# A graph network's prologue: 101-row tables loaded as 96 and 5 rows, the normalisation moved in front of the index work, the first table stored ahead of the flag

## What was changed

Tables with `NIT` = 101 rows (`prep_i`, `prep_si`, the store to `code_d`) are moved as rows 0 to 95 and rows 96 to 100. The load of x goes to ScalarE's queue, ahead of its weights. The tables by column (`prep_dt`, `prep_ci`) come last on SyncE's queue and get a semaphore of their own. The zero stores and the first table store stand ahead of the tile bases, before the flag. On VectorE the clears and the normalisation stand in front of the index work, and the codes in front of the index maxima. The 14 loads of `root_all` move from ScalarE's queue to GpSimd's, and the waits for them move from before the flag to where the root matrix is placed in `fast()`. The general path, which does not run here, gets the waits that match; that part of the diff is left out.

```diff
@@ -20,6 +20,7 @@
 HT = HQ * QT
 S = 8
 NIT = -(-E // (U * QE))
+NB = NIT // 16 * 16
 NQ = NIT * U
 NT = NQ * QT
 NH = NQ // HQ
...
@@ -373,11 +374,19 @@
         @block.sync
         def _(sp):
 
-            sp.dma_start(prep_i[:, :], dst_i).then_inc(s_edge, 16)
-            sp.dma_start(prep_dt[:, :], dst_t).then_inc(s_edge, 16)
-            sp.dma_start(xs[:, :, :], x_p).then_inc(s_x, 16)
-            sp.dma_start(prep_si[:, :], src_r).then_inc(s_edge, 16)
-            sp.dma_start(prep_ci[:, :], src_c).then_inc(s_edge, 16)
+            for rows_of in (slice(0, NB), slice(NB, NIT)):
+                sp.dma_start(prep_i[rows_of, :], dst_i[rows_of, :]).then_inc(s_edge, 16)
+            for rows_of in (slice(0, NB), slice(NB, NIT)):
+                sp.dma_start(prep_si[rows_of, :], src_r[rows_of, :]).then_inc(s_edge, 16)
+            sp.dma_start(prep_dt[:, :], dst_t).then_inc(s_cols, 16)
+            sp.dma_start(prep_ci[:, :], src_c).then_inc(s_cols, 16)
+
+            sp.wait_ge(s_zsrc, 1)
+            for m in range(B):
+                sp.dma_start(sums_rows(0, m, NROW), zero[:, :]).then_inc(s_put[m], 16)
+            for seg in range(NS):
+                sp.wait_ge(s_nodes, seg + 1)
+                sp.dma_start(table_p[:, columns(seg), :], nodes[:, columns(seg), :]).then_inc(s_tab, 16)
 
             sp.wait_ge(s_base, 1)
             sp.dma_start(base_d.rearrange("(p t) -> p t", p=NIT), prep_t[:, 0, :]).then_inc(s_bstored, 16)
...
@@ -391,13 +400,10 @@
                              ).then_inc(s_bfull, 16)
 
             sp.wait_ge(s_codes, 1)
-            sp.dma_start(code_d[0:NIT, :], prep_sc[:, :]).then_inc(s_cstored, 16)
+            for rows_of in (slice(0, NB), slice(NB, NIT)):
+                sp.dma_start(code_d[rows_of, :], prep_sc[rows_of, :]).then_inc(s_cstored, 16)
             sp.dma_start(code_d[NIT:NIT + 2, :], prep_sc[0:2, :]).then_inc(s_cstored, 16)
-            sp.wait_ge(s_cstored, 32)
-
-            sp.wait_ge(s_zsrc, 1)
-            for m in range(B):
-                sp.dma_start(sums_rows(0, m, NROW), zero[:, :]).then_inc(s_put[m], 16)
+            sp.wait_ge(s_cstored, 48)
 
             def zeros(layer):
                 for m in range(B):
...
@@ -488,7 +494,6 @@
                     load_at6(h, h)
                 for k in range(2):
                     load_code(k, 0)
-                store_table(0)
                 zeros(1)
                 sp.wait_ge(s_pick[0], 1)
                 load_code(0, 1)
...
@@ -625,6 +630,12 @@
             pool.wait_ge(s_ident0, 3)
             pool.affine_select(out=maskb[:, :], in_=maskb[:, :], compare_op=ALU.is_ge, fill=0.0,
                                base=R - 1, pattern=[[0, HQ], [R, QT], [0, S]], channel_multiplier=-1).then_inc(s_const, 1)
+            pool.wait_ge(s_clear, 1)
+            for c in range(JC):
+                pool.dma_start(root_all[c * F:(c + 1) * F, :, c * F:(c + 1) * F],
+                               root_W.rearrange("d i o -> i d o")).then_inc(s_mixw, 16)
+                pool.dma_start(root_all[JB:JB + 1, :, c * F:(c + 1) * F],
+                               root_b.rearrange("(a d) f -> a d f", a=1)).then_inc(s_mixw, 16)
 
             def fast():
                 pool.wait_ge(s_ones, 1)
...
@@ -714,6 +725,7 @@
 
         @block.scalar
         def _(act):
+            act.dma_start(xs[:, :, :], x_p).then_inc(s_x, 16)
             act.dma_start(b1[:, :], kb1.rearrange("(k a) -> k a", a=1)).then_inc(s_wt, 16)
             act.dma_start(b2t[:, :], kb2.rearrange("(a k) -> a k", a=1).to_broadcast([P, KD])).then_inc(s_wt, 16)
             for k in range(HQ):
...
@@ -723,13 +735,6 @@
             act.dma_start(wmp[:, :, :].rearrange("k i o -> k (i o)"), Wmp).then_inc(s_wt, 16)
             act.dma_start(kb3p[:, :], kb3s).then_inc(s_wt, 16)
             act.dma_start(outb[:, :], bias.rearrange("(a f) -> a f", a=1).to_broadcast([P, F])).then_inc(s_wt, 16)
-            act.wait_ge(s_clear, 1)
-            for c in range(JC):
-                act.dma_start(root_all[c * F:(c + 1) * F, :, c * F:(c + 1) * F],
-                              root_W.rearrange("d i o -> i d o")).then_inc(s_mixw, 16)
-                act.dma_start(root_all[JB:JB + 1, :, c * F:(c + 1) * F],
-                              root_b.rearrange("(a d) f -> a d f", a=1)).then_inc(s_mixw, 16)
-            act.wait_ge(s_wt, 16 * 11)
 
             def deviation(count):
 
...
@@ -743,6 +748,7 @@
                                          ACT.Gelu_apprx_tanh).then_inc(s_nodes, 1)
 
             deviation(1)
+            act.wait_ge(s_wt, 16 * 11)
 
             def fast():
 
...
@@ -920,7 +926,6 @@
         def _(pe):
             pe.wait_ge(s_wt, 16 * 11)
             pe.wait_ge(s_const, 6)
-            pe.wait_ge(s_mixw, 16 * 2 * JC)
 
             pe.wait_ge(s_relt, 1)
             for h in range(LH):
...
@@ -1237,22 +1242,38 @@
 
             dve.memset(prep_far[:, :], float(FAR))
             dve.memset(prep_bad[:, :], 0.0)
+            dve.memset(zero[:, :], 0.0).then_inc(s_zsrc, 1)
+            dve.memset(nodeT[:, :, :], 1.0)
+
+            dve.wait_ge(s_x, 16)
+            norm(1)
+            for seg in range(NS):
+                nc.vector.tensor_scalar(nodes[:, columns(seg), :], nodes[:, columns(seg), :], 0.0, None,
+                                        ALU.max).then_inc(s_nodes, 1)
 
             dve.wait_ge(s_edge, 64)
             link(nc.vector.tensor_copy(prep_f[:, :, :].rearrange("n t e -> n (t e)"), prep_i[:, :]))
             link(nc.vector.tensor_reduce(prep_t[:, 0, :], prep_f[:, :, :], axis=AX.X, op=ALU.min))
             nc.vector.tensor_reduce(prep_h[:, 0, :], prep_t[:, 0, :].rearrange("n (h t) -> n h t", h=LH),
                                     axis=AX.X, op=ALU.min).then_inc(s_base, 1)
-            dve.memset(zero[:, :], 0.0).then_inc(s_zsrc, 1)
-            dve.memset(nodeT[:, :, :], 1.0)
+
+            def split(n, a, b, div):
+
+                link(nc.vector.tensor_scalar(a, n, 1.0 / div, 0.5 / div - 0.5, ALU.mult, ALU.add))
+                link(nc.vector.tensor_scalar(a, a, MAGIC, None, ALU.add))
+                link(nc.vector.tensor_scalar(a, a, MAGIC, None, ALU.subtract))
+                link(nc.vector.tensor_scalar(b, a, float(-div), None, ALU.mult))
+                link(nc.vector.tensor_tensor(b, b, n, ALU.add))
+
+            link(nc.vector.tensor_copy(prep_sf[:, 0, :], prep_si[:, :]))
+            split(prep_sf[:, 0, :], prep_sf[:, 1, :], prep_sf[:, 2, :], J)
+            split(prep_sf[:, 2, :], prep_sf[:, 3, :], prep_sf[:, 4, :], BG)
+            link(nc.vector.tensor_scalar(prep_sf[:, 5, :], prep_sf[:, 3, :], float(P), None, ALU.mult))
+            nc.vector.tensor_tensor(prep_sc[:, :], prep_sf[:, 5, :], prep_sf[:, 1, :], ALU.add).then_inc(s_codes, 1)
+
             link(nc.vector.tensor_reduce(prep_t[:, 1, :], prep_f[:, :, :], axis=AX.X, op=ALU.max))
+            dve.wait_ge(s_cols, 32)
             link(nc.vector.tensor_copy(prep_df[:, :], prep_dt[:, :]))
-
-            dve.wait_ge(s_x, 16)
-            norm(1)
-            for seg in range(NS):
-                nc.vector.tensor_scalar(nodes[:, columns(seg), :], nodes[:, columns(seg), :], 0.0, None,
-                                        ALU.max).then_inc(s_nodes, 1)
 
             dve.wait_ge(s_const, 6)
             link(nc.vector.tensor_reduce(prep_h[:, 1, :], prep_t[:, 1, :].rearrange("n (h t) -> n h t", h=LH),
...
@@ -1271,40 +1292,26 @@
             link(nc.vector.tensor_scalar(prep_h[:, 4, :], prep_h[:, 4, :], float(WN), None, ALU.is_ge))
 
             dve.wait_ge(s_bfull, 16 * (2 + B))
-            nc.vector.tensor_tensor(rel[:, :], prep_df[:, :], rel[:, :], ALU.subtract)
-            nc.vector.tensor_copy(base_i[0:1, :], prep_hb[0:1, :])
             link(nc.vector.tensor_tensor(prep_h[:, 3, :], prep_h[:, 1, :], prep_h[:, 3, :], ALU.is_ge))
             link(nc.vector.tensor_tensor(prep_h[:, 2, :], prep_h[:, 1, :], prep_h[:, 2, :], ALU.is_gt))
             link(nc.vector.tensor_tensor(prep_h[:, 4, :], prep_h[:, 4, :], prep_h[:, 3, :], ALU.add))
             link(nc.vector.tensor_tensor(prep_h[:, 4, :], prep_h[:, 4, :], prep_h[:, 2, :], ALU.add))
             link(nc.vector.tensor_reduce(prep_h[:, 7, 1:2], prep_h[:, 4, :], axis=AX.X, op=ALU.add))
             nc.vector.tensor_reduce(prep_bad[0:NIT, 0:1], prep_h[:, 7, :], axis=AX.X, op=ALU.add).then_inc(s_fit, 1)
+            nc.vector.tensor_tensor(rel[:, :], prep_df[:, :], rel[:, :], ALU.subtract)
+            nc.vector.tensor_copy(base_i[0:1, :], prep_hb[0:1, :])
 
             link(nc.vector.tensor_tensor(sel[:, :], ident[:, 0:R], ident[:, O32:O32 + R], ALU.add))
             for j in range(2, 4):
                 link(nc.vector.tensor_tensor(sel[:, :], sel[:, :], ident[:, j * O32:j * O32 + R], ALU.add))
-            dve.wait_ge(s_fitsum, 1)
-            link(nc.vector.tensor_copy(relS[:, :].rearrange("p (n h) -> p h n", h=LH),
```

(40 more changed lines are left out.)

## The program it belongs to

```python
def reference(x, src, dst, edge_attr_6, edge_attr_8, ...):
    # 12500 nodes x 16 features, 412500 edges sorted by dst
    h = jnp.maximum(_layernorm(x), 0.0)
    w = (gelu(gelu(edge_attr_6 @ kW1 + kb1) @ kW2 + kb2) @ kW3 + kb3).reshape(-1, 16, 16)
    for i in range(4):
        msg = jnp.einsum('ei,eio->eo', h[src], w)
        agg = segment_sum(msg, dst) * inv_deg
        h = gelu(agg + h @ root_W[i] + root_b[i])
    x = x + h
    h = jnp.maximum(_layernorm(x), 0.0)
    msg = jnp.einsum('ea,aoi,ei->eo', edge_attr_8, weight_matrix, h[src])
    return x + relu(segment_sum(msg, dst) + bias)
```

## Where the time went without the edit

| quantity | value |
|---|---|
| median of 3 | 16603.95 us (16582.31 to 16608.27) |
| profiled execution, its time | 16610.02 us |
| profiled execution, its span | 16608.2 us |
| TensorE (PE) busy | 15394.5 us (93%) |
| GpSimd (POOL) busy | 12227.3 us (74%) |
| VectorE (DVE) busy | 8831.9 us (53%) |
| ScalarE (ACT) busy | 3756.1 us (23%) |
| mean DMA rate over the span | 69 GB/s |

### One profiled run, no edit

How to read it: one execution, slowest core, us unless ns; L and a number is a source line. 1 busy time by engine, 2 the same in 40 slices (tenths; PEclk the granted TensorE clock), 3 DMA queues, 4 the chain that set the end, 5 groups by cost and what they waited for, 6 DMA issues and landing times.

```text
span 16608.2 us, 459753 instructions
## 1 busy us (share of the span) xinstructions
PE 15394.5 (93%) x161382; PEld 13561.5 (82%) x161382; DVE 8831.9 (53%) x20888; ACT 3756.1 (23%) x8730; POOL 12227.3 (74%) x12538
## 2 busy tenths in 40 slices
PE   6999999999999999989999998999999989999898
PEld 4777777777888888888888888888888877777776
DVE  4444444445555555555555555555555555555555
ACT  2434444432111111111111111111111111111111
POOL 4777777776777777777777777777777767777777
PEclk9999999999999999999999999999999999999999
DMA  2222222223333333333333333333333311111111
GB/s 73 69 69 69 70 69 69 69 69 81 84 85 84 85 85 85 85 88 85 84 85 84 85 85 88 84 85 85 85 85 85 85 32 20 19 19 19 20 20 25
DMA packets 1305408, 1141.11 MB, mean 69 GB/s; under 512 B 536016, under 2 KB 879529, under 8 KB 1304989
## 3 DMA queue, kind: packets, MB, share of 16 engines
q1 hardware_dynamic: 903106, 1036.38, 22.3%
q0 software_dynamic: 400768, 103.40, 8.4%
q10 hardware_dynamic: 1472, 0.47, 0.0%
HBM read 905.90 MB, written 233.11 MB: 69 GB/s over the span
## 4 chain that ended last, share of the span: by engine, by line
PE 40%; POOL 26%; issue 13%; DMA 13%; DVE 5%; another core or an unknown queue 1%; ACT 0%; DVEq 0%; POOLq 0%; SPq 0%; ACTq 0%
POOL xj L641 26%; PE pm L976 12%; DMA xj<-table,idxh 12%; PE pz L1053 9%; PE ph L1053 6%; PE ph L955 4%; PE ph L948 4%; DVE xb L1383 3%; PE px L964 2%; PE phalf L991 1%; DMA idxh<-in_src_h 1%; PE phalf L998 1%; DVE zm L1448 0%; DVE z L1367 0%
## 5 line engine op out<-in xcount | busy, mean ns | idle before, releaser
L641 POOL DMA_INDIRECT xj<-table,idxh x12524 | 12224.8, 976 | 4350.2 <-issue 3981.4
L1383 DVE TENSOR_TENSOR xb<-xj,hot 128x512 f32<-128x512 f32 x4040 | 2813.8, 696 | 5566.9 <-DMA xj<-table,idxh 5421.4
L772 ACT COPY mom<-pm 128x512 f32<-128x512 f32 (+1 forms) x4040 | 2355.2, 583 | 10734.6 <-PE pm L976 10678.9
L1053 PE MATMUL pz<-pieces,pick 128*128 128x224 bf16 x42420 | 4456.4, 261 | 0.0
L1053 PEld LDWEIGHTS pz<-pieces,pick 128*128 128x128 bf16 x42420 | 4030.0, 100 | 434.8 <-issue 410.4
L976 PE MATMUL pm<-xb,h2e 128*128 128x128 f32 x25856 | 3658.8, 285 | 634.2 <-DVE xb L1383 625.9
L976 PEld LDWEIGHTS pm<-xb,h2e 128*128 128x128 f32 x25856 | 3152.2, 192 | 1135.7 <-DVE xb L1383 963.4
L1053 PE MATMUL ph<-pieces,pick 128*128 128x224 bf16 x33936 | 3580.0, 262 | 75.5 <-DVE pieces L1427 75.5
L1053 PEld LDWEIGHTS ph<-pieces,pick 128*128 128x128 bf16 x33936 | 3253.1, 100 | 209.2 <-issue 181.6
L1433 DVE TENSOR_SCALAR pick<-code,jbase 128x512 bf16<-128x512 f16 x6377 | 1987.7, 381 | 2.5 <-DMA code<-code_d 2.5
L1367 DVE TENSOR_TENSOR z<-ph,b2t 128x512 f32<-128x512 f32 x809 | 558.2, 690 | 1907.3 <-PE ph L955 1903.9
(11 more groups left out here) (119 smaller groups left out, 5789.4 us busy)
## 6 DMA issues: line engine op xcount, KB each, us to landing
h2e<-h_d SPq DMA_DIRECT2D x2428, 256.0 KB
h_d<-h2e SPq DMA_DIRECT2D x812, 256.0 KB, 2.1
xj<-table,idxh POOLq DMA_INDIRECT x12524
code<-code_d SPq DMA_DIRECT2D x912, 128.0 KB
idxh<-in_src_h SPq DMA_DIRECT2D x1012, 8.0 KB
sums_d<-sums SPq DMA_DIRECT2D x1010, 6.4 KB
at6h<-in_attr6h SPq DMA_DIRECT2D x816, 12.0 KB
at8h<-in_attr8h SPq DMA_DIRECT2D x204, 64.0 KB
```

The source lines that it names most:

```text
L641: pool.indirect_dma_start(xj[:, u, k, 0:F], None, table[:, :], bass.IndirectOffsetOnAxis(ap=idxh[:, u // HQ, u % HQ * QT + k:u % HQ * QT + ...
L772: nc.scalar.copy(mom[0:rowsn, u // HQ, u % HQ * QT:(u % HQ + 1) * QT, :, :].rearrange("p t i s -> p (t i s)"), pm[u % 2][0:rowsn, :]).then ...
L1053: last = nc.tensor.matmul(pzk[k][t // 2][:, t % 2 * ZW:(t % 2 + 1) * ZW], pick[:, k, j, t * P:(t + 1) * P], pieces[:, j, c, :], start=j == ...
L1383: nc.vector.tensor_tensor(xb[:, u % 4, :, :, :], xj[:, u, :, 0:F].unsqueeze(3).to_broadcast([P, QT, F, S]), hot[:, u, :, :].unsqueeze(2).t ...
```

## Forecast, written ahead of the run

It took the kernel as bound by its five edge passes, left alone, with the change in the serial prologue: 83 us to the flag and 7 us behind it, together 90 us, passed on whole, likeliest 16515 us, range 16485 to 16545.

## Measured

The edit hardly moved the run time (-0.45%).

The kernel after takes 16525.91 us (median of 5, 16523.79 to 16544.56) against 16607.98 us before (median of 5, 16582.31 to 16617.26). The ratio is 0.9955, 95% interval 0.9942 to 0.9968: 0.45% faster. The profiled execution of after has a span of 16524.1 us against 16608.2 us, 84.1 us shorter.

A forecast was written before the change was run, and what follows sets the result against it.

The forecast's parts named there:

- one term mis-sized: Behind the flag: with the table stored early, VectorE's own chain sets the first spread, at about 15 us; 7 us less.
- The main cause: Prologue loads: 101 rows read as going through one engine; in 96 and 5 rows they should spread.
- 2.8 MB at 249 GB/s: Prologue: x, the first index table and the source table load in about 11 us; normalisation can start near 12 us.
- the flag at 64 to 68 us: End of the prologue: flag ready at about 64 to 68 us instead of 149.2, 83 us less.
- The 14 root loads on GpSimd's queue: Prologue, GpSimd's queue: the root weights have 60 us and cost nothing.
- The forecast's other side: Five passes: another phase, gathers further ahead, losing 0.25 us a trip, would end at about 16640 us; chance of slower 0.02.

## Review

### Why the prediction was right, with one term mis-sized

**The main cause.** The kernel became 82 us faster (16607.98 to 16525.91 us, ratio 0.9955, interval 0.9942 to 0.9968) because two index tables of 101 rows, 2.1 MB, no longer go through one of the 16 DMA engines. Between 40 and 60 us the trace of before shows a DMA share of 0.06, one sixteenth, and 27 GB/s, while VectorE waits 92.8 us for its first input. With the two tables and the store of the codes cut into 96 and 5 rows and nothing else changed, all loads of indices and x were in by 23.3 us: that kernel took 16547.14 us and had its flag at 78.65 us instead of 149.19. With the tables cut as 97 and 4 rows and all else as in the kernel after, VectorE idled 60.4 us at the same 0.06 and 27 GB/s, the flag came at 124.42 us instead of 67.27, and the kernel took 16578.23 us. Those two changes leave no room for a cause in the number of transfers or in the order alone. By the kernel's time the cut alone gave 61 us of the 82 (ratio 0.9963, interval 0.9950 to 0.9975); the passes began 73.4 us sooner with it, and the difference lies within what the passes vary by.

The Trainium skill states the rule (DMA: Bandwidth & Descriptors, the section on why a DMA increments its semaphore by 16 and not by 1): a transfer uses the largest number of engines up to 16 that divides the size of the slowest dimension (not counting those of size 1) on both of its sides. By that rule 101 and 97 rows, both prime, get one engine, 96 rows get 16 and 5 rows get 5. The traces agree, with 27 GB/s and a share of 0.06 for 101 and for 97 rows; what the 5 rows got cannot be read from them.

**The slow load held up others.** The forecast took 2.8 MB at 249 GB/s and let the normalisation begin at 12 us; it began at 15.7 us, as the DMA engines moved 196 GB/s on the mean until then and other tables' bytes among them. Before, x (128 rows) had needed 56.2 us from its issue to landing on the same queue behind the first two tables, one of them of 101 rows. After, it needed 14.9 us. With the cut alone it stood on the old queue behind the same tables and needed 17.3 us, so what had held it was the 101-row load and not the shared queue as such. With 97 and 4 rows and x on a queue of its own it needed 11.5 us: beside the slow load its own queue did keep it free. That it found the other engines nearly idle there is the likely reason for the shorter time, but was not tried.

**The work between loads and flag.** The forecast put the flag at 64 to 68 us, and it came at 67.3. That hit is partly luck: its terms (start at 12 us, 51.4 us of VectorE work less 2 us of clears, 2 to 3 us of waits) add up to 63.4 to 64.4 us, the rest of the range has no term, and the late start of the normalisation, 3.7 us, fell into it. From VectorE's first instruction on data to the flag's end it is 51.7 us now and 55.5 us before. Of the 3.8 us, 3.6 are found: the two clears (1.5 and 0.5 us), 0.3 us of idle time at them, and 1.3 us of ScalarE's table load, which now runs while x is in flight (7.77 us) and not in the middle of the normalisation (117.11 us). The new order had a second use: it filled with the normalisation the time in which the index tables were still landing. With the cut alone the flag came at 78.65 us, so behind the cut the order is worth 11.4 us, and the cut itself 70.5 us. Taken the other way round the shares differ: in the kernel with 97 and 4 rows the new order, with the load still slow (97 rows on the one engine instead of 101), brought the flag from 149.2 to 124.4 us, 24.8 us, and the spread load the other 57.1 us.

**The term that was mis-sized: the table stored ahead of the flag.** The forecast read the waits behind the flag (store, then gather, then VectorE's spread, 22.5 us) as the path to the passes and counted 7 us for storing the table early. The spread did come 15.1 us after the flag, as forecast, but the first moments product on TensorE, the first that reads a spread, went only from 24.8 to 22.9 us after it. With the store put back behind the flag, and the gathers 7.9 us later, that product began 21.8 us after the flag, so the early store gives nothing there. (That kernel's one run took 16561.53 us, 36 us above the median of after, of which 32.6 us lie in three layers that read their tables alike in both kernels; whether the early store pays later in the first layer stays open.) What comes last is TensorE's own order: the product waits behind the hidden-layer products and the picking products, and these behind VectorE's first bias addition and its 14 comparisons. With that addition moved in front of the comparisons the product began at 87.1 us instead of 90.2. Of the waits behind the flag, one was on this path: the comparisons had waited 2.5 us for their codes before and wait for nothing after. The store of the codes, 101 rows, had held SyncE's queue for 9.2 us, until 2.5 us past the flag, with the fast path's loads behind it. With the cut alone that wait of the queue was 1.2 us and over before the flag, the comparisons' wait was gone, and the product came 21.9 us after the flag although the table was still stored behind it; so even this small gain needs only the cut. In the kernel after, the picking products start 2.1 us sooner behind the flag than before and the moments product 1.9 us.

The 0.2 us between the two are TensorE's clock. From its first products of the fast path into the picking products TensorE ran at the lower of its two levels (1.2 GHz) in every kernel here. In the kernel after, 8 hidden-layer products took 2.05 us at 82.3 us and the next 8 like them 1.06 us at 91.4 us, at the upper level (2.4 GHz); between the two it worked without a pause. Before, the rise came within the first picking products (3.82 us), after, only during the moments product (picking products 4.10 us). The forecast had no term for this.

The misreading is easy to make: the 5.5 us that VectorE's spread waited for the gather were idle time of an engine whose consumer was busy until 173.9 us anyway.

**The 14 root loads on GpSimd's queue** were rightly put at nothing: GpSimd had issued them by 10.7 us, and the wait for them cost no time at 81.3 us.

The forecast time of 16515 us was 11 us low: about 5 us are the table store, 4 us are the median of before, which was 16604 us at the forecast and 16608 us beside the result, and 1 us is the flag, which moved by 81.9 us and not by 83.

**The passes.** The forecast's other side, a loop that falls into another rhythm, did not come about. The five passes kept their length: from the first moments product to the end it is 16434.3 us before and 16434.0 us after. But single profiles of the same loops differ by more than the terms behind the flag: the three layers from the mixing of the first to that of the fourth, whose code no kernel here changed, took 9377 to 9422 us. That is why 82 us are clear and a term of 2 or 7 us can only be read from the start times in a trace, never from the time of a run.

### What to carry to other kernels

Look at the DMA share of a stretch in which engines wait for loads: a share that sits at 0.06 is that of one busy engine of 16, and the row count of the transfer is the first thing to look at. Move a row count such as 101 as a multiple of 16 and a rest, stores as well as loads; here one extra row in the large part (97 instead of 96) put the flag 57 us later. Before counting a wait as saved, follow it to the engine that is busiest: a spread that comes 7 us sooner is worth nothing if the product that reads it stands behind other work until then.

### What the runs showed of the hardware beside that

Most of the gathers issued on GpSimd in the first 100 us take 0.94 us. Beside VectorE's subtractions with two SBUF inputs they took 2.01 us (at 72.37 us) and 2.07 us (at 75.93 us) in the kernel after, and 0.94 us beside a cast with one input (at 74.69 us):

```profile
71.76 1.79 DVE L1432 TENSOR_TENSOR tmp<-nodes,pieces 128x1568 f32<-128x1568 f32 x1
...
72.37 2.01 POOL L652 DMA_INDIRECT xj<-table,idxh  x1 [0.30 <-issue]
...
73.58 1.79 DVE L1433 CAST pieces<-tmp 128x1568 bf16<-128x1568 f32 x1
...
74.69 0.94 POOL L652 DMA_INDIRECT xj<-table,idxh  x1 [0.30 <-issue]
75.40 1.79 DVE L1434 TENSOR_TENSOR pieces<-tmp,pieces 128x1568 bf16<-128x1568 f32 x1
75.93 2.07 POOL L652 DMA_INDIRECT xj<-table,idxh  x1 [0.30 <-issue]
```

The Trainium skill (GPSIMD Engine Reference, the section on specifications) says that GpSimd shares its SBUF interfaces with VectorE and contends with instructions that have two SBUF inputs or run in a mode that uses two ports; these few rows agree with the first, but no experiment here isolated it, and other rows show that it is not all: beside the comparisons, which read one tile, gathers took 0.94 us in the kernel after (at 78.31 us) and 2.22 us with the table stored late (at 78.94 us); the DMA share in 78 to 80 us was 0.55 and 1.01. In the other direction the 14 comparisons on VectorE took 4.29 and 4.42 us with gathers beside them all along (the kernel after, and that with the early bias addition) and 3.76 us with one gather beside their second half.
